# Output weights centred beforehand, epsilons inside the norm aggregates, and attention sums ahead of values

**Profile.** How to read it: one execution, slowest core, us unless ns; L and a number is a source line. 1 busy time by engine, 2 the same in 40 slices (tenths; PEclk the granted TensorE clock), 3 DMA queues, 4 the chain that set the end, 5 groups by cost and what they waited for, 6 DMA issues and landing times.

```text
span 118.1 us, 2769 instructions; the slowest of 8 cores (117.4 to 118.1 us)
## 1 busy us (share of the span) xinstructions
PE 107.8 (91%) x1034; PEld 94.2 (80%) x1034; DVE 70.6 (60%) x252; ACT 63.5 (54%) x185; POOL 28.9 (24%) x57
## 2 busy tenths in 40 slices
PE   6989997999999999995999998979999798999991
PEld 6868895999987789784799975656969586999990
DVE  1367376534658788664479984988666675521241
ACT  4025813575437899893067358664730661774730
POOL 5148917187003000200780005401021011000000
DMA  1799999999999999620000000000000000000000
GB/s 44 142 216 218 269 244 334 305 314 354 323 357 341 308 329 315 279 100 0 0 3 6 3 0 0 6 0 0 0 0 6 0 0 0 0 3 6 0 0 25
DMA packets 4048, 14.31 MB, mean 121 GB/s; under 512 B 577, under 2 KB 1730, under 8 KB 3394
## 3 DMA queue, kind: packets, MB, share of 16 engines
q1 hardware_dynamic: 4034, 14.13, 38.4%
HBM read 14.06 MB, written 0.07 MB: 120 GB/s over the span
## 4 chain that ended last, share of the span: by engine, by line
PE 61%; DVE 19%; ACT 7%; issue 4%; DMA 4%; POOL 1%; SPq 1%; POOLq 1%; DVEq 0%
PE bank L1554 16%; PE bank L1573 12%; PE bank L1341 5%; ACT hs L568 5%; PE bank L1480 4%; DMA params<-params_in 4%; PE bank L1466 2%; PE bank L1304 2%; DVE rinv L883 2%; DVE negmb L874 2%; PE bank L1328 1%; ACT early L634 1%; PE bank L1448 1%; POOL rs L405 1%; PE bank L1295 1%
## 5 line engine op out<-in xcount | busy, mean ns | idle before, releaser
L1554 PE MATMUL bank<-xnT,moe 128*128 128x128 f32 x160 | 21.8, 278 | 0.3 <-DVE xnT L793 0.3
L1554 PEld LDWEIGHTS bank<-xnT,moe 128*128 128x128 f32 x160 | 19.5, 192 | 0.7 <-DVE xnT L793 0.7
L669 ACT ACTIVATE hs<-bank,moe 128x128 f32<-128x128 f32 x48 | 13.9, 368 | 8.3 <-PE bank L1554 8.3
L1466 PE MATMUL bank<-ones 128*128 128x128 f32 x104 | 16.2, 297 | 1.1 <-POOL ones L407 1.1
L1573 PE MATMUL bank<-moe,hs 128*128 128x128 f32 x120 | 16.6, 278 | 0.0
L1466 PEld LDWEIGHTS bank<-ones 128*128 128x128 f32 x104 | 14.9, 214 | 1.5 <-POOL ones L407 1.0
L1573 PEld LDWEIGHTS bank<-moe,hs 128*128 128x128 f32 x120 | 14.8, 192 | 0.4
L401 POOL TENSOR_TENSOR rstd<-veps,neghalf 128x1 f32<-128x1 f32 x7 | 3.9, 558 | 37.1 <-DVE veps L779 31.3
L1026 DVE SCALAR_TENSOR_TENSOR acc<-bank,wgt,acc 128x128 f32<-128x128 f32 x16 | 5.6, 348 | 10.2 <-PE bank L1573 10.1
L522 ACT ACTIVATE early<-bank 128x384 f32<-128x384 f32 (+2 forms) x11 | 5.4, 491 | 5.9 <-PE bank L1727 2.1
L1480 PE MATMUL bank<-early 128*128 128x128 f32 x48 | 6.6, 281 | 0.0
(11 more groups left out here) (339 smaller groups left out, 219.9 us busy)
## 6 DMA issues: line engine op xcount, KB each, us to landing
moe<-moe_in SPq DMA_DIRECT2D x4, 1028.0 KB, 16.9
moe<-moe_in SPq DMA_DIRECT2D x4, 768.0 KB, 19.3
moe<-moe_in SPq DMA_DIRECT2D x4, 514.0 KB, 11.8
params<-params_in SPq DMA_DIRECT2D x1, 1100.0 KB, 11.5
params<-params_in SPq DMA_DIRECT2D x1, 802.0 KB, 7.5
params<-params_in SPq DMA_DIRECT2D x1, 768.0 KB, 9.3
params<-params_in SPq DMA_DIRECT2D x1, 455.0 KB, 5.1
early<-gens_in SPq DMA_DIRECT2D x1, 384.0 KB, 4.7
```

Source lines behind the costliest of these rows:

```text
L669: last = nc.scalar.activation(hs[:, e % RING, 128 * c:128 * (c + 1)], src[:, 128 * c:128 * (c + 1)], ACT.Gelu, bias=expert(m, e)[:, bias_a ...
L1466: mm(bank[ps][:, 0:128], ones[:], ones[:], start=True, stop=True)
L1554: last = mm(dst, expert(m, e)[:, cols], xnT[:, n], start=True, stop=True)
```

**Old kernel.**

- time, median of 3: 120.02 us
- the profiled execution's own time: 119.84 us
- its span (slowest core, 6): 118.1 us
- spans of the 8 cores: 117.4 to 118.1 us
- granted clock: 1.000 on seven cores, 0.997 on one
- PE busy: 107.8 us (91%)
- DVE busy: 70.6 us (60%)
- ACT busy: 63.5 us (54%)
- POOL busy: 28.9 us (24%)

**Task.**

```
def _layernorm(x, eps=1e-05):
    m = mean(x); v = var(x)
    return (x - m) / sqrt(v + eps)

x = x + L0_xattn(_layernorm(x), ctx)
x = x + L0_ffn(_layernorm(x))       # its own layer norm inside; 8 experts
x = x + L1_xattn(_layernorm(x), ctx)
x = x + L1_ffn(_layernorm(x))       # 8 experts
x = x + L2_xattn(_layernorm(x), ctx)  # causal softmax attention, 16 heads of 8
x = x + L2_ffn(_layernorm(x))       # ternary weights, 8-bit activations
x = x + L3_xattn(_layernorm(x), ctx)
x = x + L3_ffn(_layernorm(x))       # 8 experts

def L3_xattn(x, context):           # inner width 512, 8 heads of 64
    q = layer_norm(x @ Wq, ln_q_g, ln_q_b)
    k, v = split(context @ Wkv), with a null key and value ahead
    q = softmax(q, axis=-1) * 8; k = softmax(k, axis=2)
    out = q @ (k^T v)               # per head
    out = layer_norm(out, ln_out_g, ln_out_b)
    return out @ Wout
```

**Change tried.** Three things are done. First, the column sums of `gwo` are formed on TensorE in the feed-forward stage before (in the place of four `keep_clock` matmuls, which stand behind the later bias product instead), scaled by 1/512 and copied out by ScalarE, and subtracted from `gwo` on GpSimd; the last attention's end loses its mean term. Second, `bn` gets a third tuple of (count 0, mean 0, sum of squares n times epsilon), filled at the start, so that bn_aggr gives the variance with epsilon in it, and the additions are left out. Third, in the attention of stage 2 (the third) `values(r)` is split into `sums(r)` and `products(r)`, with the last sums ahead of the last two groups of products.

```
-        bn = sb("bn", [T, 6])
+        EPS_TUPLES = [EPS, EPS ** 2 / (1.0 + EPS)]
+        bn = sb("bn", [T, 3, 9])
...
# GpSimd
-                nc.gpsimd.tensor_tensor(rstd[:, n:n + 1], veps[:, n:n + 1], neghalf[:], ALU.pow).then_inc(rstd_ready, 1)
+                nc.gpsimd.tensor_tensor(rstd[:, n:n + 1], mv[:, n, 1:2], neghalf[:], ALU.pow).then_inc(rstd_ready, 1)
...
+            nc.gpsimd.memset(bn[:, :, 6:9], 0.0).then_inc(shifts_made, 1)
+            pool.wait_ge(shifts_made, 1)
+            for k, m2 in enumerate((D * EPS_TUPLES[0], D * EPS_TUPLES[1], INNER * EPS_TUPLES[0])):
+                nc.gpsimd.memset(bn[:, k, 8:9], m2).then_inc(shifts_made, 1)
...
             nc.gpsimd.tensor_scalar(x_unscaled[:], x[:], hsc[:, 2:3], wsc[:, 1, 2:3], ALU.mult, ALU.mult).then_inc(x_unscaled_ready, 1)
+            pool.wait_ge(lno_ready, 1)
+            nc.gpsimd.tensor_tensor(gwo, gwo, lno[:, 1].unsqueeze(1).broadcast_to([128, BLOCKS, D]),
+                                    ALU.subtract).then_inc(layer_made, 1)
             deviation3(0)
...
# ScalarE, linear_attention
                 act.wait_ge(gram_ps, 1)
+                act.wait_ge(lno_ps, 1)
                 nc.scalar.activation(wq_gram[:], bank[6][:, 0:128], ACT.Copy, scale=1.0 / INNER).then_inc(gram_ready, 1)
+                nc.scalar.activation(lno[:, 1], bank[6][:, 128:256], ACT.Copy, scale=1.0 / INNER).then_inc(lno_ready, 1)
                 norm_turned(6)
-                act.wait_ge(lno_ps, 1)
-                copy(lno, bank[6][:, 0:256].rearrange("p (k n) -> p k n", k=2)).then_inc(lno_ready, 1)
+                act.wait_ge(lno_ps, 2)
+                copy(lno[:, 0], bank[6][:, 0:128]).then_inc(lno_ready, 1)
...
# VectorE, layer_norm
-                link(nc.vector.bn_stats(bn[:], src))
-                link(nc.vector.bn_aggr(mv[:, n], bn[:]))
+                stats = bn[:, 1] if n == 1 else bn[:, 0]
+                link(nc.vector.bn_stats(stats[:, 0:6], src))
+                nc.vector.bn_aggr(mv[:, n], stats).then_inc(veps_ready, 1)
+                dve.wait_ge(veps_ready, n + 1 if n < 6 else n)
                 if n == 5:
 
                     nc.vector.tensor_scalar(xn[:, n], src, mv[:, n, 0:1], None, ALU.subtract).then_inc(xn_ready, 1)
-                    nc.vector.tensor_scalar(veps[:, n:n + 1], mv[:, n, 1:2], EPS, None, ALU.add).then_inc(veps_ready, 1)
                     return
-                shift = EPS ** 2 / (1.0 + EPS) if n == 1 else EPS
-                nc.vector.tensor_scalar(veps[:, n:n + 1], mv[:, n, 1:2], shift, None, ALU.add).then_inc(veps_ready, 1)
...
# VectorE, end of linear_attention
-                link(nc.vector.bn_stats(bn3[:, 1], o3))
-                link(nc.vector.bn_aggr(mv3[:, 1], bn3[:, 1]))
-                nc.vector.tensor_scalar(ve3[:, 1:2], mv3[:, 1, 1:2], EPS, None, ALU.add).then_inc(ve3_ready, 1)
-                nc.vector.tensor_scalar(ve3[:, 2:3], mv3[:, 1, 0:1], -1.0, None, ALU.mult)
-                dve.wait_ge(lno_ready, 1)
+                link(nc.vector.bn_stats(bn[:, 2, 0:6], o3))
+                nc.vector.bn_aggr(mv3[:, 1], bn[:, 2]).then_inc(ve3_ready, 1)
+                dve.wait_ge(ve3_ready, 2)
+                dve.wait_ge(lno_ready, 2)
                 link(nc.vector.tensor_tensor(acc[:, 1], x[:], lno[:, 0], ALU.add))
                 dve.wait_ge(rs3_ready, 2)
                 dve.wait_ge(y3_ps, 1)
-                link(nc.vector.scalar_tensor_tensor(acc[:, 0], lno[:, 1], ve3[:, 2:3], bank[5][:, 0:128], ALU.mult, ALU.add))
-                link_x(nc.vector.scalar_tensor_tensor(x[:], acc[:, 0], rs3[:, 1:2], acc[:, 1], ALU.mult, ALU.add))
+                link_x(nc.vector.scalar_tensor_tensor(x[:], bank[5][:, 0:128], rs3[:, 1:2], acc[:, 1], ALU.mult, ALU.add))
...
# TensorE, third attention
-                    values(0)
+                    sums(0)
                     less_maxima(3)
-                    values(1)
-                    values(2)
-                    values(3)
+                    sums(1)
+                    products(0)
+                    sums(2)
+                    products(1)
+                    sums(3)
+                    products(2)
+                    products(3)
...
# TensorE, bit_ffn
                 mm(bank[6][:, 0:128], centring[:], guard[:], start=False, stop=True).then_inc(gram_ps, 1)
-                keep_clock(7)
+                pe.wait_ge(layer_made, GWO_MADE)
+                for j in range(BLOCKS):
+                    last = mm(bank[6][:, 128:256], ones[:], gwo[:, j], start=j == 0, stop=j == BLOCKS - 1, skip_group_check=True)
+                last.then_inc(lno_ps, 1)
+                keep_clock(3)
...
# TensorE, linear_attention
-                pe.wait_ge(layer_made, GWO_MADE)
+                pe.wait_ge(lno_ready, 1)
                 for j in range(BLOCKS):
-                    mm(bank[6][:, 0:128], par("lno_b", j, 1).broadcast_to([128, T]), par("l3_wo", 128 * j, 128),
-                       start=j == 0, stop=j == BLOCKS - 1)
-                for j in range(BLOCKS):
-                    last = mm(bank[6][:, 128:256], ones[:], gwo[:, j], start=j == 0, stop=j == BLOCKS - 1, skip_group_check=True)
+                    last = mm(bank[6][:, 0:128], par("lno_b", j, 1).broadcast_to([128, T]), par("l3_wo", 128 * j, 128),
+                              start=j == 0, stop=j == BLOCKS - 1)
                 last.then_inc(lno_ps, 1)
-                keep_clock(3)
+                keep_clock(7)
...
                 keep_clock(1)
+                pe.wait_ge(layer_made, GWO_CENTRED)
                 for j in range(BLOCKS):
                     pe.wait_ge(o3T_ready, j // 2 + 1)
                     last = mm(bank[5][:, 0:128], o3T[:, j], gwo[:, j], start=j == 0, stop=j == BLOCKS - 1)
```

More of the change, by code:

```diff
@@ L123, in build @@
         log_gain = sb("log_gain", [128, 1])
-        bn = sb("bn", [T, 6])
+        EPS_TUPLES = [EPS, EPS ** 2 / (1.0 + EPS)]
+        bn = sb("bn", [T, 3, 9])
         mv = sb("mv", [T, 8, 2])
-        veps = sb("veps", [T, 9])
+        veps = sb("veps", [T, 1])
         rstd = sb("rstd", [T, 9])
@@ L237, in build @@
         lno = half_diff[:]
-        bn3 = sb("bn3", [T, 2, 6])
         mv3 = sb("mv3", [T, 2, 2])
@@ L253, in build @@
             "ones_made", "vz_made", "bd_made", "ident_made", "layer_made")]
-        GAMMA_MADE, CAUSAL_MADE, GWO_MADE = 1, 2, 3
+        GAMMA_MADE, CAUSAL_MADE, GWO_MADE, GWO_CENTRED = 1, 2, 3, 4
         dchain, pchain = sem("dchain"), sem("pchain")
+        shifts_made = sem("shifts_made")
         x_ready, mv_ready, xn_ready, xnT_ps, xnT_ready = [sem(n) for n in (
@@ L400, in deviation @@
                 pool.wait_ge(veps_ready, n + 1 if n < 6 else n)
-                nc.gpsimd.tensor_tensor(rstd[:, n:n + 1], veps[:, n:n + 1], neghalf[:], ALU.pow).then_inc(rstd_ready, 1)
+                nc.gpsimd.tensor_tensor(rstd[:, n:n + 1], mv[:, n, 1:2], neghalf[:], ALU.pow).then_inc(rstd_ready, 1)
             def deviation3(k):
                 pool.wait_ge(ve3_ready, k + 1)
-                nc.gpsimd.tensor_tensor(rs3[:, k:k + 1], ve3[:, k:k + 1], neghalf[:], ALU.pow).then_inc(rs3_ready, 1)
+                shifted = mv3[:, 1, 1:2] if k else ve3[:, 0:1]
+                nc.gpsimd.tensor_tensor(rs3[:, k:k + 1], shifted, neghalf[:], ALU.pow).then_inc(rs3_ready, 1)
             nc.gpsimd.memset(ones[:], 1.0).then_inc(ones_made, 1)
@@ L474, in _ @@
             pool.wait_ge(x_ready, 1)
-            link(nc.gpsimd.tensor_tensor(rstd[:, 8:9], veps[:, 8:9], neghalf[:], ALU.pow))
+            link(nc.gpsimd.tensor_tensor(rstd[:, 8:9], veps[:], neghalf[:], ALU.pow))
             link(nc.gpsimd.tensor_scalar(xres[:, 0], x[:], mv[:, 1, 0:1], rstd[:, 8:9], ALU.subtract, ALU.mult))
@@ L770, in layer_norm @@
                 src = out_of(n // 2) if n in (1, 3, 5) else x[:]
-                link(nc.vector.bn_stats(bn[:], src))
-                link(nc.vector.bn_aggr(mv[:, n], bn[:]))
+                stats = bn[:, 1] if n == 1 else bn[:, 0]
+                link(nc.vector.bn_stats(stats[:, 0:6], src))
+                nc.vector.bn_aggr(mv[:, n], stats).then_inc(veps_ready, 1)
+                dve.wait_ge(veps_ready, n + 1 if n < 6 else n)
                 if n == 5:
                     nc.vector.tensor_scalar(xn[:, n], src, mv[:, n, 0:1], None, ALU.subtract).then_inc(xn_ready, 1)
-                    nc.vector.tensor_scalar(veps[:, n:n + 1], mv[:, n, 1:2], EPS, None, ALU.add).then_inc(veps_ready, 1)
                     return
-                shift = EPS ** 2 / (1.0 + EPS) if n == 1 else EPS
-                nc.vector.tensor_scalar(veps[:, n:n + 1], mv[:, n, 1:2], shift, None, ALU.add).then_inc(veps_ready, 1)
                 if n == 1:
-                    nc.vector.tensor_scalar(veps[:, 8:9], mv[:, 1, 1:2], EPS, None, ALU.add).then_inc(mv_ready, 1)
+                    nc.vector.tensor_scalar(veps[:], mv[:, 1, 1:2], EPS_TUPLES[0] - EPS_TUPLES[1], None, ALU.add).then_inc(mv_ready, 1)
                     residual(0)
@@ L1236, in _ @@
```

(17 more changed lines are left out.)

**Effect.** The kernel now needs 0.59% less time.

The changed kernel takes 119.31 us (median of 4 runs, 119.07 to 119.39), against 120.06 us for the kernel before in runs beside it (119.7 to 120.19). The ratio is 0.9941, 95% interval 0.9925 to 0.9957: 0.75 us faster. The forecast was 119.3 us.

What follows compares the result with a forecast made beforehand. A serial chain at the last attention's end (VectorE's statistics, GpSimd's power, VectorE's last sums, next norm) was taken to bound the kernel. 0.5 + 0.2 + 0.05 gives about 0.7 us off 120.02, so 119.3 us, range 118.7 to 119.9.

Steps and rivals of the forecast that it cites:

- The last stage starts about 0.5 us earlier: End of the last attention and the norm that follows: mean's and epsilon's removal start the last stage about 0.5 us earlier.
- The removed operation: End of the last attention: the mean's removal takes out one VectorE operation, from 97.12 to 97.51, so 0.39 us.
- The earlier power: End of the last attention: without epsilon's addition the power starts about 0.2 us sooner; waiting for the matmul leaves some 0.06.
- The filler stays in front of the turn of x: Norm after the last attention: power 0.2 us sooner, but filler weight loads end at 98.35, centred x ready just before.
- The other norms give 0.2 us together: Other norms: same addition lost, but turned x and its copy end nearly as late; 0.05 to 0.1 us at each of three.
- The sums' move brings 0.05 us at most: Third attention, sums ahead of values: VectorE quantizes weights until 78.13, reciprocal starts at 78.18, so 0.05 us at most.
- GpSimd's subtraction and the column sums cost nothing: Both lie in idle time or in place of filler, with microseconds before their use.
- the way to no gain that was named: Fillers and copies swallow all but the removed operation; GpSimd's 128x512 subtraction slows VectorE's quantized stage some 0.3 us: 119.9 us.
- the fills at the start: Start of the kernel, on GpSimd: short, and overlap the wait for the first weights.

**Why the prediction was right in total, and where its terms were off.**

**The main cause.** The kernel became 0.75 us faster (119.31 us against 120.06, ratio 0.9941, interval 0.9925 to 0.9957) because small serial operations of VectorE, and in one place a wait for TensorE, left the path at the ends of stages. In intervals between events of the traces, from the first masked keys to the end, it fell from 109.29 to 108.47 us, by 0.82. The largest part at one place is the mean's term at the end of the last attention: with only that taken out of the kernel before, the interval fell by 0.33 us, to 108.96, practically all of it between the statistics of o3, the last attention's output ahead of its norm, and those of the next norm (2.62 to 2.30 us). With only the epsilons inside the aggregates it fell by 0.34 us, over five norms. With only the sums moved it fell by 0.15 us. The three add up to 0.82, what the whole change gives, so they don't overlap.

**"The last stage starts about 0.5 us earlier."** The mechanism was right, the size was 0.39: 0.32 at the end of the last attention and 0.07 from the norm behind it (1.74 to 1.67 us). Two parts of the term were mis-sized.

- The removed operation was put at 0.39 us, the step from the first to the second old operation. It gave 0.33, with the rest of the kernel as before. TensorE's output matmul started 0.65 us after the statistics of o3 instead of 0.55, and the last sum 1.91 us after them where the old first operation had started at 1.85, since the change gave that matmul a second semaphore to wait for, the one for the centred weights. With that wait moved to the turn of the exponentials, earlier in the same stage, the matmul was back at 0.55 but the turn started 0.09 us later, and nothing was gained in all. With it put on a filler matmul, whose result nobody reads, the matmul was at 0.55, the stretch from the statistics of o3 to those of the next norm took 2.23 us instead of 2.30, and the whole 108.41 instead of 108.47. The Trainium skill (Perfetto Trace Analysis, Identifying Dependency Chains) says that an instruction that waits on several engines may get separate semaphore instructions inserted ahead of it. The runs here don't show whether that is what happened, but they show what the second wait cost: 0.06 us at the last sum, with the output matmul's start 0.10 us later, and nothing on a filler.
- The earlier power was to add 0.06 us. It added nothing: with the epsilons alone the power was done 0.21 us sooner (1.56 instead of 1.77 us after the statistics), and the next operation started at 1.86 as before (1.85). The prediction took the matmul's end, 0.06 us before the power's, as the time from which the operation could start sooner. But this operation starts 0.13 to 0.14 us after the recorded end of the output matmul in every kernel measured here (1.71 to 1.85 before, 1.78 to 1.91 after), so the matmul held it at 1.85 already in the kernel before.

**"The filler stays in front of the turn of x."** It did stay in front in TensorE's queue, but did not hold the turn. In the kernel after, the filler's weight loads ended at 98.24, the centred x at 98.26, and the turn's weight load began at 98.31, 0.05 us behind the centred x as in the kernel before (98.79 and 98.84). What cut the gain of that norm to 0.07 us, with the power starting 0.17 us sooner behind its statistics, was the other branch: VectorE's product of the two then waited for ScalarE's copy of the turned x and no longer for the turned deviation, and the centred x itself came only 0.03 us sooner (0.87 instead of 0.90 us behind the statistics).

**"The other norms give 0.2 us together."** The reason was right, that the centred x is turned and copied beside the power, so that only part of each addition comes off. The size was 0.29: 0.10 ahead of the first experts, 0.05 at the second attention, 0.09 ahead of the second experts and 0.05 at the third attention. The third tuple in the aggregate lengthened it only from 0.18 to 0.20 us.

**"The sums' move brings 0.05 us at most."** This step failed. In the kernel before, VectorE was indeed busy with quantizing weights, recorded until 78.13, with the reciprocal of the third attention's sums at 78.18, and the prediction took that gap of 0.05 us as all there was to gain. But the reciprocal was waiting for TensorE's last sums, recorded until 78.11. The trace of the kernel before could have shown it: the reciprocal starts 0.07 us after the recorded end of the last sums there, and just so in the first attention (14.53 and 14.60), where VectorE had been idle for 2.06 us. With only the sums moved they came 0.22 us sooner, and the reciprocal started 0.09 us before the recorded end of the operation ahead of it: 0.12 us came off between query and reciprocal, and 0.13 in the whole change. The Trainium skill (Perfetto Trace Analysis, DVE / Act Engine Instruction) describes how records can overlap: a record's end is the acknowledgement of the last write, and the next instruction may begin to fetch its data once the one ahead has finished executing, before that. The trace agrees, with overlaps of 0.08 us (whole change) and 0.09 (sums alone).

**"GpSimd's subtraction and the column sums cost nothing."** They themselves cost nothing, but the wait for their result was left out of the sum: it is the 0.06 us above. The subtraction took 1.26 us from 86.73, done 7.7 us before its first reader at 95.74, and the quantized stage beside it took 15.22 us, as before; so the way to no gain that was named, this subtraction slowing VectorE by some 0.3 us, did not occur. Nor did the fills at the start delay the first stage: on core 0 of the kernel after they ran on GpSimd from 1.32 to 1.65 us, while the first statistics waited for x until 2.59. From the first masked keys to the statistics ahead of the first experts it took 10.66 us with and without them. The first masked keys came at 6.74 us before and 6.67 us with the epsilons' part alone, but vary from 6.2 to 7.2 us with the arrival of the weights.

The terms forecast were 0.5, 0.2 and 0.05, which add up to 0.75 and were written as about 0.7. The measured ones are 0.39, 0.29 and 0.13, together 0.81. The first was too high and the others too low, so the total came out right partly by luck: the errors cancel.

**What to carry to other kernels.**

Where a stage ends in a chain of small operations, count the operations between the last statistics and the next matmul, and move what depends on weights alone out of it; but find what comes second beside the chain, since that is what is left to hold it. To see which of two near neighbours holds an operation, compare its distance from each with a place where only one of them can hold it. Where one more wait ahead of a critical instruction is satisfied long before, put it on an earlier instruction with slack. For effects under half a per cent, compare intervals between events inside the traces: these repeated within 0.04 us where the times of whole runs spread by 0.3 to 0.5 us.

**What the runs showed of the hardware that was not expected.**

- A second wait on an instruction of TensorE that the path waits for started the matmul 0.09 to 0.10 us later and its weight load 0.06 to 0.07, though that semaphore had been satisfied for microseconds: 0.55 to 0.65 us at the output matmul, 0.47 to 0.56 at the turn of the exponentials. On a filler it cost the path nothing.
- The records of the quantizing operation and of the reciprocal behind it on VectorE overlap by 0.08 to 0.09 us once TensorE's sums come early, so the gap of 0.05 us between them in the kernel before was a wait of about 0.13.
- GpSimd's power of one number per token took 0.66 us in the last attention's end of the changed kernel and 0.55 us in the same place with the epsilons alone and with the mean alone; it did not matter, as the matmul ended later. What lengthened it was not tried.
